# Attention's exponential as two halves of 512 columns on three rotating PSUM banks, with four banks for the first-pass tiles

**Profile.** How to read it: one execution, slowest core, us unless ns; L and a number is a source line. 1 busy time by engine, 2 the same in 40 slices (tenths; PEclk the granted TensorE clock), 3 DMA queues, 4 the chain that set the end, 5 groups by cost and what they waited for, 6 DMA issues and landing times. The chain is left out here.

```text
span 1285.6 us, 17029 instructions
## 1 busy us (share of the span) xinstructions
PE 953.5 (74%) x5335; PEld 562.8 (44%) x5335; DVE 778.9 (61%) x2234; ACT 569.8 (44%) x1005; POOL 432.7 (34%) x627
## 2 busy tenths in 40 slices
PE   2487405997488971625999999999999940999990
PEld 1263403865367771411233333333333220999990
DVE  3255874248664428815988889889888420454534
ACT  0335106023432100920466666766667730765653
POOL 6741330050252205322000145125224344455554
PEclk9999999599568886865799999999999975999995
DMA  2210003000830000194003031230300071898906
GB/s 55 53 34 1 0 3 150 1 1 1 323 153 1 1 1 14 68 170 106 2 2 50 2 59 40 32 51 16 54 2 8 11 295 27 264 328 293 295 24 200
DMA packets 64559, 102.65 MB, mean 80 GB/s; under 512 B 12415, under 2 KB 46192, under 8 KB 63434
## 3 DMA queue, kind: packets, MB, share of 16 engines
q1 hardware_dynamic: 55690, 90.83, 24.8%
q0 software_dynamic: 6656, 8.44, 2.4%
q10 hardware_dynamic: 2112, 2.10, 0.5%
HBM read 75.80 MB, written 30.80 MB: 83 GB/s over the span
## 5 line engine op out<-in xcount | busy, mean ns | idle before, releaser
L1365 DVE TENSOR_REDUCE att_maxes<-psum 128x1 f32<-128x512 f32 x512 | 326.1, 684 | 46.9 <-PE psum L1596 40.1
L1557 ACT ACTIVATE rt_arena<-psum 128x1024 f32<-128x1024 f32 x256 | 252.8, 1022 | 150.5 <-PE psum L1615 147.9
L1596 PE MATMUL psum<-rt_arena 96*128 96x512 bf16 x512 | 189.5, 406 | 20.7 <-DVE att_vv L1359 10.3
L1615 PE MATMUL psum<-rt_arena 99*128 99x512 bf16 x512 | 154.3, 384 | 1.0 <-DMA rt_arena<-max_dram 0.6
L1628 PE MATMUL psum<-rt_arena,att_vv 128*32 128x512 f32 x1024 | 137.0, 608 | 0.6 <-ACT rt_arena L1557 0.6
L1596 PEld LDWEIGHTS psum<-rt_arena 96*128 96x128 bf16 x512 | 49.9, 98 | 196.2 <-DVE att_maxes L1365 143.2
L1893 ACT ACTIVATE moe_he<-psum,rt_b 128x256 f32<-128x256 f32 x256 | 102.0, 475 | 52.0 <-PE psum L1918 51.7
L1825 POOL DMA_INDIRECT y_dram<-moe_ye,moe_dest x80 | 77.8, 973 | 86.4 <-DVE moe_ye L1873 56.8
L1918 PE MATMUL psum<-moe_xe_t,rt_arena 128*128 128x128 f32 (+1 forms) x512 | 81.5, 303 | 1.6 <-DVE moe_xe_t L1865 1.6
L1924 PE MATMUL psum<-rt_arena,moe_he 128*128 128x128 f32 x632 | 80.9, 275 | 1.0 <-ACT moe_he L1893 1.0
L1278 POOL TENSOR_SCALAR att_neg_max<-att_row_max 128x16 f32<-128x16 f32 x16 | 4.1, 257 | 223.5 <-DVE att_row_max L1372 223.5
(11 more groups left out here) (291 smaller groups left out, 1703.4 us busy)
## 6 DMA issues: line engine op xcount, KB each, us to landing
rt_arena<-in_moe_w SPq DMA_DIRECT2D x64, 576.0 KB, 5.7
rt_arena<-terms_dram SPq DMA_DIRECT2D x96, 128.0 KB, 6.3
moe_xe<-buf_dram SPq DMA_DIRECT2D x64, 130.0 KB, 5.4
buf_dram<-xa SPq DMA_DIRECT2D x4, 2048.0 KB, 15.7
terms_dram<-att_terms SPq DMA_DIRECT2D x16, 384.0 KB, 5.6
ffn_tv_w<-in_tv_w SPq DMA_DIRECT2D x2, 2048.0 KB
y_dram<-xa SPq DMA_DIRECT2D x2, 2048.0 KB, 26.0
moe_y_got<-y_dram SPq DMA_DIRECT2D x4, 512.0 KB, 8.4
```

Source lines behind the costliest of these rows:

```text
L1365: dve.reduce_max(maxes[:, w % 2, i % MAXES:i % MAXES + 1], spare_bank(n)[:], AXX).then_inc(bank_freed, 1)
L1557: act.activation(probs[:, t % P_SLOTS, :], pair, ACT.Exp, scale=DH ** -0.5).then_inc(exp_done, 1)
L1596: pe.matmul(take_bank(n)[:], q6[0:ROWS, slot, h, qt * P:(qt + 1) * P], k6[0:ROWS, slot, h, half * GC:(half + 1) * GC], start=True, stop=Tr ...
L1615: last = pe.matmul(k.ps[t % 2 * 2 + j][:], k6[0:ROWS + 3, slot, h, kt * P:(kt + 1) * P], q6[0:ROWS + 3, slot, h, qh * GC:(qh + 1) * GC], s ...
```

**Old kernel.**

| what | value |
|---|---|
| median time | 1286.02 us (1285.54 to 1289.68, 3 runs) |
| profiled execution | 1287.43 us, span 1285.6 us |
| PE busy over the span | 953.5 us (74%) |
| DVE busy | 778.9 us (61%) |
| ACT busy | 569.8 us (44%) |
| window 640 to 680 us: PE, DVE, ACT busy | 39.36, 35.37, 26.71 us of 40 |
| window 920 to 960 us: PE, DVE, ACT busy | 38.10, 34.39, 25.89 us of 40 |

**Reference program.**

```python
x1 = layernorm(x, ln1_g, ln1_b)
q = (x1 @ wq).reshape(B, S, NH, dh)
k = (x1 @ wk).reshape(B, S, NH, dh)
v = (x1 @ wv).reshape(B, S, NH, dh)
scores = jnp.einsum('bqhd,bkhd->bhqk', q, k) * dh ** (-0.5)
p = jax.nn.softmax(scores, axis=-1)
attn_out = jnp.einsum('bhqk,bkhd->bqhd', p, v).reshape(B, S, H) @ wo
x = x + attn_out
x2 = layernorm(x, ln2_g, ln2_b).reshape(B * S, H)
...
probs = jax.nn.softmax(x2 @ wr, axis=-1)
gate_v, gate_i = jax.lax.top_k(probs, TOP_K)
...
h = jax.nn.gelu(jnp.einsum('ech,ehf->ecf', buf, w1) + b1[:, None, :])
y = jnp.einsum('ecf,efh->ech', h, w2) + b2[:, None, :]
```

**Change tried.** The exponential of a step becomes two instructions of 512 columns, each waiting for its own score matmul. Score tile m (two a step) goes to bank m modulo 3, waits for exponential m - 3, and is announced by itself; the counters `scored` and `exp_done` now count halves, and the waits on them are doubled. Bank 3 joins the rotation of the first-pass tiles and the other uses, and each of these waits for the use four places earlier.

```diff
--- before.py
+++ after.py
@@ -1039,6 +1039,7 @@
     ROWS = len(Q_TERMS) * DH
     SLOTS, P_SLOTS = 3, 8
     LAST = UNITS * STEPS
+    SCORE_BANKS = 3
     GROUPS = LAST // HG
 
     terms_dram = nc.dram_tensor("terms_dram", (2, B, 3, H, S), BF16).ap()
@@ -1159,7 +1160,7 @@
         TURN, OUT, STATS, AGGR, ROUGH, NEWTON, APPLY, X_TURN, LOGITS = 6, 8, 9, 11, 12, 14, 17, 20, 22
         CHOOSE, HOT, BOTH, PREFIX, PICK, POS, ADDR, SCATTER = 24, 27, 28, 31, 33, 35, 36, 37
         END = LAST + SCATTER + 2 * GT
-        SPARE = (4, 5, 7)
+        SPARE = (3, 4, 5, 7)
         BY_ACT = ("att_turn", "x_turn", "logit", "prefix")
         stream, frees, freed_at = {}, [], {}
         freed = {bank_freed: 0, act_freed: 0}
@@ -1195,6 +1196,9 @@
         def v_bank(g):
             return k.ps[6 + g % 2]
 
+        def score_bank(m):
+            return k.ps[m % SCORE_BANKS]
+
         with nc.Block() as block:
             @block.sync
             def _(sp):
@@ -1203,7 +1207,7 @@
                 def load(u):
                     b, hg, slot = u // 2, u % 2, u % SLOTS
                     if u >= SLOTS:
-                        sp.wait_ge(scored, STEPS * (u - SLOTS + 1))
+                        sp.wait_ge(scored, 2 * STEPS * (u - SLOTS + 1))
                     for j, (dst, order) in enumerate(((q6, Q_TERMS), (k6, K_TERMS))):
                         for r, term in enumerate(order):
                             src = terms_dram[j, b, term, hg * HG * DH:(hg + 1) * HG * DH, :].rearrange(
@@ -1240,7 +1244,7 @@
                     if 1 <= u and u + SLOTS - 1 < UNITS:
                         load(u + SLOTS - 1)
                 sp.dma_start(sh.b1[:], d["moe_b1"]).then_inc(sh.b1_in, 16)
-                sp.wait_ge(scored, LAST)
+                sp.wait_ge(scored, 2 * LAST)
                 sp.wait_ge(pv_done, GROUPS)
                 for e in range(sh.W_SLOTS):
                     sh.load_weights(sp, e)
@@ -1550,11 +1554,12 @@
                             act.wait_ge(mixed_turned, o)
                         act.activation(mixed[:], k.ps[6][:], ACT.Copy).then_inc(mixed_kept, 1)
                     if t < LAST:
-                        act.wait_ge(scored, t + 1)
                         if t >= P_SLOTS:
                             act.wait_ge(pv_done, (t - P_SLOTS) // HG + 1)
-                        pair = k.psum[:, t % 2 * 2 * GC:(t % 2 + 1) * 2 * GC]
-                        act.activation(probs[:, t % P_SLOTS, :], pair, ACT.Exp, scale=DH ** -0.5).then_inc(exp_done, 1)
+                        for j in range(2):
+                            act.wait_ge(scored, 2 * t + j + 1)
+                            act.activation(probs[:, t % P_SLOTS, j * GC:(j + 1) * GC], score_bank(2 * t + j)[:], ACT.Exp,
+                                           scale=DH ** -0.5).then_inc(exp_done, 1)
                     for n, kind, x in stream[t]:
                         if kind in BY_ACT:
                             free[kind](n, x)
@@ -1608,20 +1613,20 @@
                     if t % (STEPS // 2) == 0:
                         pe.wait_ge(max_in[slot][qh], 16 * (u // SLOTS + 1))
                         pe.wait_ge(k_ones_set, 1)
-                    if t >= 2:
-                        pe.wait_ge(exp_done, t - 1)
                     for j in range(2):
                         kt = 2 * kp + j
-                        last = pe.matmul(k.ps[t % 2 * 2 + j][:], k6[0:ROWS + 3, slot, h, kt * P:(kt + 1) * P],
-                                         q6[0:ROWS + 3, slot, h, qh * GC:(qh + 1) * GC], start=True, stop=True)
-                    last.then_inc(scored, 1)
+                        if 2 * t + j >= SCORE_BANKS:
+                            pe.wait_ge(exp_done, 2 * t + j - SCORE_BANKS + 1)
+                        pe.matmul(score_bank(2 * t + j)[:], k6[0:ROWS + 3, slot, h, kt * P:(kt + 1) * P],
+                                         q6[0:ROWS + 3, slot, h, qh * GC:(qh + 1) * GC], start=True,
+                                  stop=True).then_inc(scored, 1)
 
                 def times_v(g, j):
 
                     u, qh, kp, _ = step_of(HG * g)
                     b, hg = u // 2, u % 2
                     kt = 2 * kp + j
-                    pe.wait_ge(exp_done, HG * (g + 1))
+                    pe.wait_ge(exp_done, 2 * HG * (g + 1))
                     if kt == 0 and g:
                         pe.wait_ge(mixed_kept, g // (TB // 2))
                     for h in range(HG):
@@ -1705,7 +1710,7 @@
                             times_v(g, j)
                     for n, kind, x in uses[1:]:
                         fill[kind](n, x)
-                pe.wait_ge(exp_done, LAST)
+                pe.wait_ge(exp_done, 2 * LAST)
                 pe.wait_ge(summed_up, NG)
                 pe.matmul(k.ps[0][:, 0:E1], ones16[:], so_far[:, NG], start=True, stop=True).then_inc(counted, 1)
                 sh.load_masks(pe)
```

**Forecast.** The prediction took TensorE as the bound where the change acts. It summed -4 us (fourth bank), +3 us (score waits) and +2.2 us (tail) to +1.2 us, forecasting 1287 us, between 1278 and 1297.

**Effect.** Change in run time: -0.39%.

| kernel | median us | ratio to before, 95% interval |
|---|---|---|
| before | 1289.15 (12 runs, in turn with the changed one) | |
| changed | 1283.82 (12 runs) | 0.9961 (0.9946 to 0.9975) |

The change makes the kernel 0.4% faster, 5.3 us between the medians. The range of the prediction holds the time; its likeliest case, a change within 0.3%, is not what came: the sum said 1.2 us slower, and the kernel became faster.

The account below looks back on a forecast made before the run.

Parts of the forecast that it names:

- likeliest case: Whole kernel: time within 0.3% of before, no clear change; chance 0.39.
- the size of the fourth bank's gain: Stretches where VectorE's other work holds banks back: 4 us gained of 7.6 us that TensorE idled before L1596.
- The wait for the first exponential: Plain cycles, three score banks: fourth score matmul waits for the first's exponential, 0.03 us in about 100 cycles, 3 us lost.
- The stretch after the last first-pass tile: Tail without first-pass tiles: ScalarE becomes the limit, about 22 steps at 0.1 us, 2.2 us lost.
- The strongest way to the other side: Three score banks have slack everywhere; fourth tile bank removes nearly all the 7.6 us and small hidden stalls: 1279 us.

**Why the change was faster, and what the prediction missed.**

**The main cause.** The fourth bank of the rotation through which the first-pass tiles and the matmuls of finished chunks pass makes the kernel faster; the split of the exponential does not. With the exponential in halves on three score banks but only three banks in that rotation the kernel took 1293.43 us, with the fourth bank 1284.27 us on the same chip: 9.2 us by the medians, and 12.3 us between the start times of the same matmuls in the two traces, or 10.8 without two falls of the clock in the slower one. With only the split, on four score banks and three banks in the rotation, it took 1288.53 us against 1287.65 before, ratio 1.0001 (0.9983 to 1.0019).

**Where the bank helps.** TensorE takes its work in program order, and each use of the rotation waits for the use three, now four, places earlier to be read. In plain cycles (two attention steps without work for a finished chunk) the bank changes nothing: they take 2.89 us with three banks in the rotation and with four. When VectorE normalises an output or does routing work between two of its 0.68 us reductions, it frees banks late, and TensorE stops with its whole queue behind it: with three banks the logit matmuls started 0.98 us after the pair of tiles ahead of them, with four 0.43 us. Two cycles with such work took 8.4 us with three banks and 7.4 with four.

**The step that missed: the size of the fourth bank's gain.** The prediction had the mechanism, banks freed late in stretches with side work, and priced it at 4 us, from 7.6 us that TensorE idled ahead of the first-pass tiles for want of a bank. It measured about 11. With 10.8 in place of 4 its sum of +1.2 us would have been -5.6. Three things went into the 4 us. First, the 7.6 us was misread: 4.2 of it is a single wait at 596.8 us, before the first attention step, when VectorE's reductions had themselves been held up by a DMA. Rows of the kernel before, first of its timeline from 590 to 602 us, then of its waits from 640 to 1000 us (in total, times, longest):

```profile
596.05 6.07 DVE L1365 TENSOR_REDUCE att_maxes<-psum 128x1 f32<-128x512 f32 x10 [4.99 <-DMA terms_dram<-att_terms]
596.79 5.39 PE L1596 MATMUL psum<-rt_arena 96*128 96x512 bf16 x9 [4.22 <-DVE att_maxes L1365]
```

```profile
PE psum L1596 <- DVE att_maxes L1365: 5.0, 14, 0.7
```

A first wait of 3.8 us stayed in the changed kernel, and inside the attention only 5.0 us of this kind were to be had, 3.5 of which stayed too. That error alone would have made the price smaller. Secondly, only one kind of use was counted: between the kernels with three and four banks in the rotation 5.1 us lie ahead of first-pass tiles, and 6.3 us ahead of the logits, the output projection, the transposes of the normalised rows and the transposed maxima. Thirdly, the idle column hides most of such stalls. A 512-column matmul has a record of 0.38 us, yet the next starts 0.22 us after it, so a stall of up to 0.16 us leaves no idle time and a longer one shows only its rest. In the cycles at full clock the two kernels were 10.2 us apart, of which 4.0 were visible as idle and 6.2 stood in the busy column. "Perfetto Trace Analysis" of the Trainium skill, section "Tensor Engine Instruction (MATMUL, LD_WEIGHTS)", says that the end of a matmul's record is estimated and not observed; these two traces agree, by those 6.2 us.

**The wait for the first exponential: the mechanism right, the size by luck.** The prediction saw that with three score banks the fourth score matmul of a cycle has almost no slack to the exponential of the first, and priced it at 0.03 us in each of 100 cycles, 3 us. Measured: plain cycles 2.84 us before and 2.89 after, about 0.05 us in each of 67 cycles, 3.5 us; the price of one was too low and the count too high. With four score banks the cycle was 2.84 us again, so it is the bank and not the added waits and signals.

**The stretch after the last first-pass tile: the cost near, the cause wrong.** The prediction gave 2.2 us, because two exponentials of 512 columns would keep ScalarE 1.2 us a step. That is less than the 1.25 us a step that it read for TensorE, so its own figures gave no loss. The cost was 3.1 us between the traces, but ScalarE's work was not the reason: with four score banks eight halves took 4.03 us, where four exponentials of 1024 columns had taken 3.90, only 0.03 us a step more. The halves start 1.97 / 4 = 0.49 us apart and last 0.60 us, so one begins about 0.11 us before the record of the other ends. "ScalarE: Activation LUTs" of the Trainium skill, section "What ACT_TABLE_LOAD costs", says that ACTIVATE instructions in a row overlap by about 93 ns; this trace shows about 110. What costs is the round trip through three banks: TensorE waits for the first exponential of a cycle and ScalarE then idles 0.39 us, so that the cycle takes 2.46 us, against 1.97 with four score banks.

**The sum.** -10.8 for the bank, +3.5 for the plain cycles and +3.1 for the late ones make -4.2 us. From first to last score matmul the traces differ by -5.0 us; the medians differ by -5.3 on the first chip and by -3.4 on the second. What is left is of the size of single events that differ from trace to trace: a fall of the clock, about 0.7 us in the trace of the kernel before, and waits for the DMA of the row maxima, 0.64 us in that trace and 1.00 in the changed one. As a check, taking the fourth score bank away from the kernel with the split alone cost 4.9 us by the medians (1288.53 to 1293.43), with wide intervals, where the two costs together say 6.6. The strongest way to the other side that the prediction named was that the fourth bank takes away small hidden stalls too, and that the three score banks have slack everywhere; the first half is much of what happened, the second is not.

**What to carry to other kernels.**

When an in-order engine feeds several readers through rotating PSUM banks, price another bank by the distance between the starts of neighbouring matmuls, compared with that of an undisturbed stretch, over every kind of use that passes the rotation; the idle column of matmuls showed only a part here (4.0 of 10.2 us). Look at where in time a total of waits lies before it is used: more than half of one total lay outside the stretch that it was taken for. Ask separately what splitting an instruction gives and what the bank that it frees gives: here the split cost no time that the runs could show and freed a bank, the bank gave 11 us, and the shallower score rotation took 7 back. A rotation whose round trip just fits the cycle can become the limit where the other work ends, as here (2.46 us a cycle instead of 1.97).

**What the runs showed beside that.**

TensorE's clock, full through most of the attention, fell to its lower level (1.2 of 2.4 GHz) for a few us there in four of the five traces, at different places, with TensorE busy before and after. Windows of the same two cycles, steps 140 to 144, with 0.15 us more at their ends (length, then busy times, then the mean granted clock), first in the kernel with three score banks and three banks in the rotation, then in the changed kernel on the same chip:

```profile
846.74:855.82 9.08, 8.21 (x39) 2.14 (x39) 8.17 (x25) 4.24 (x8) 4.39 (x19) 0.81 0.46 71
```

```profile
848.01:856.04 8.03, 6.84 (x39) 2.02 (x39) 7.78 (x26) 4.34 (x8) 3.40 (x14) 1.00 0.33 59
```

In the first the granted clock averages 0.81. Its two cycles take 8.93 us there; the same cycles 64 steps earlier, in the same trace and at full clock, take 8.18 us, so one such fall costs about 0.7 us. The rest of the difference between the two windows is the bank. The two traces of the changed kernel agree to 0.01 us in 110 of the 112 cycles from step 8 to step 232, which makes such a fall easy to tell from an effect of a change.
